# 272-column stores, scores and raw scores in two row tiles in turn, and an earlier mean for the first chunk

## The edit

Four things are done in one diff.

- Stores of raw scores are 272 columns wide (1,088 bytes a row) in place of 267 (1,068); the pitch stays 288.
- The stacks are 64 rows deep a head. Two heads stand in one stack slot: the even one in partitions 0 to 63, the odd one in 64 to 127. `q_stack` holds 3 pairs of heads (before: 3 heads), `k_stack` 2 pairs. Halves of heads are taken in the order even/first, odd/first, even/second, odd/second, and raw groups run three halves ahead, so scores and the raw groups beside them are in different partitions. On TensorE a raw group follows each of the two score matmuls of a step.
- `bd` is kept in four buffers of a half head; keys of the first two heads are loaded in the stage before; the first two quarters of the output are projected and their moments taken inside the loop.
- In the first stage, chunk 0 is loaded before the core's own sequences, the mean is estimated before the own transposes, the high and low part of chunk 0 are made ahead of the later own pairs, and chunk 0 is multiplied right after the first own convolution.

```diff
-STACK = 96
+STACK = 64
-STEP = 6
+STEP = 4
...
+        self.STORED = 272
...
 def load_stack(sp, s, stack, parts, which, slots, head, loaded, only=None):
-    place = head % stack.shape[1]
+    pair, side = divmod(head, 2)
+    place = pair % stack.shape[1]
     for slot, part in enumerate(slots):
+        row = STACK * side + slot
         if only in (None, part):
-            sp.dma_start(stack[slot:STACK:STEP, place, :, :]...
+            sp.dma_start(stack[row:STACK * (side + 1):STEP, place, :, :]...
+
+def tile_rows(head):
+    return slice(STACK * (head % 2), STACK * (head % 2 + 1))
...
         sp.dma_start(w_in[:, :], tok_w).then_inc(w_loaded, 16)
+        load_chunk(0)
         for part in range(2):
...
             if part == 0:
-                load_chunk(0)
+                for i, v in enumerate((tok_b, tok_gamma, tok_beta)):
+                    sp.dma_start(vec[:, i:i + 1], ...).then_inc(vec_loaded, 16)
...
         pe.wait_ge(w_copied, 2)
+        estimate_mean()
         transpose_x(0)
         for n in range(s.PAIRS):
             if n + 1 < s.PAIRS:
                 transpose_x(n + 1)
             convolve(n)
             if n == 0:
-                estimate_mean()
+                add_lags(0, range(SIZES[0]))
...
         turn_edges()
-        add_lags(0, range(SIZES[0]))
...
-        copy_x(0)
-        copy_x(1)
-        copy_y(0)
         act.wait_ge(m_ready, 1)
         nc.scalar.activation(m_rows[:, :], ...).then_inc(m_copied, 1)
...
+        copy_x(0)
+        copy_x(1)
+        high_part(0)
+        copy_y(0)
+        high_part(1)
         for n in range(2, s.PAIRS):
             copy_x(n)
             copy_y(n - 1)
-        high_part(0)
...
+        sum_steps(0, first_sum[:, :], first_summed)
         dve.wait_ge(w_cut, 1)
...
         cut_x(0)
-        sum_steps(0, first_sum[:, :], first_summed)
-        for n in range(1, s.PAIRS):
-            cut_x(n)
+        cut_x(1)
+        low_part(0)
+        sum_steps(0, sums[:, 0, :], summed)
...
+        for n in range(2, s.PAIRS):
+            cut_x(n)
+        low_part(1)
...
+            sp.wait_ge(low_cut[KEYS], s.PAIRS)
+            for head in range(2):
+                load_stack(sp, s, k_stack, parts, KEYS, KEY_SLOTS, head, k_loaded)
...
+        def half_of(m):
+            pair, rest = divmod(m, 4)
+            return 2 * pair + rest % 2, rest // 2
         def step(n):
-            head, rest = divmod(n, s.B)
-            a, pair = divmod(rest, s.PAIRS)
+            head, a = half_of(n // HALF_STEPS)
+            pair = n % HALF_STEPS
...
-                                  [[s.PITCH, s.WROWS], [s.group_step(), s.CHUNK], [1, s.WCOLS]]),
+                                  [[s.PITCH, s.WROWS], [s.group_step(), s.CHUNK], [1, s.STORED]]),
...
+                    if rest in (1, 2) and 2 * pair + rest + 1 < s.H:
+                        load_queries(2 * pair + rest + 1)
+                    if rest == 3 and 2 * pair + 2 < s.H:
+                        load_keys(2 * pair + 2)
+                    if rest == 0:
+                        load_keys(2 * pair + 1)
...
-                nc.tensor.matmul(raw_bank(q)[0:s.WROWS, 0:s.WCOLS + 1], queries,
-                                 p_stack[:, head, window:window + s.WCOLS + 1], start=True, stop=True)\
+                nc.tensor.matmul(raw_bank(q)[0:s.WROWS, 0:s.STORED], queries,
+                                 p_stack[rows, pair, window:window + s.STORED], start=True, stop=True)\
...
             def scores(n):
                 for i, b in enumerate(batches):
                     last = nc.tensor.matmul(s_p[n % 2][0:s.TT, s.TP * i:s.TP * (i + 1)],
-                                            q_stack[:, head % Q_SLOTS, s.TT * a:s.TT * (a + 1), b],
-                                            k_stack[:, head % K_SLOTS, b, :], start=True, stop=True)
-                last.then_inc(s_ready, 1)
+                                            q_stack[rows, pair % Q_SLOTS, s.TT * a:s.TT * (a + 1), b],
+                                            k_stack[rows, pair % K_SLOTS, b, :], start=True, stop=True)
+                    if i == 1:
+                        last.then_inc(s_ready, 1)
+                    if i < len(beside):
+                        raw(beside[i])
...
-                for q in raw_groups(n):
-                    raw(q)
                 if 4 <= n < N + 4:
                     values(n - 4)
...
-            for f in range(1, QUARTERS):
+                if n in MOMENTS_BESIDE:
+                    moments(MOMENTS_BESIDE.index(n))
+            for f in range(len(MOMENTS_BESIDE), QUARTERS):
                 moments(f)
```

More of the change, by code:

```diff
@@ L67, in __init__ @@
         assert self.D == PARTS and self.H * self.DK == self.D and self.T == 252 and self.B == 8 and self.ALL == 64
-        assert self.WROWS == PARTS and self.SHIFT >= 0 and (self.WROWS - 1) * self.PITCH + self.WCOLS <= self.group_step()
+        assert self.WROWS == PARTS and self.SHIFT >= 0 and self.WCOLS <= self.STORED
+        assert (self.WROWS - 1) * self.PITCH + self.STORED <= self.group_step()
     def group_step(self):
@@ L91, in build @@
         biases = sb("biases", [PARTS, 7])
-        p_stack = sb("p_stack", [STACK, s.H, s.PW], F32R)
-        q_stack = sb("q_stack", [STACK, Q_SLOTS, s.TP, s.B], F32R)
-        k_stack = sb("k_stack", [STACK, K_SLOTS, s.B, s.TP], F32R)
+        p_stack = sb("p_stack", [PARTS, s.H // 2, s.PW], F32R)
+        q_stack = sb("q_stack", [PARTS, Q_SLOTS, s.TP, s.B], F32R)
+        k_stack = sb("k_stack", [PARTS, K_SLOTS, s.B, s.TP], F32R)
         with ExitStack() as early:
@@ L104, in build @@
             xn_t = sbm("xn_t", [PARTS, s.PAIRS, s.NP])
-            q_loaded = [semm(f"q_loaded{i}") for i in range(Q_SLOTS)]
-            k_loaded = [semm(f"k_loaded{i}") for i in range(K_SLOTS)]
-            project_block(nc, s, w_heads, biases, ident, eps, y, norm, h_sb, xn_t, parts, v_sb, q_stack, q_loaded)
+            q_loaded = [[semm(f"q_loaded{i}_{j}") for j in range(2)] for i in range(Q_SLOTS)]
+            k_loaded = [[semm(f"k_loaded{i}_{j}") for j in range(2)] for i in range(K_SLOTS)]
+            project_block(nc, s, w_heads, biases, ident, eps, y, norm, h_sb, xn_t, parts, v_sb, q_stack, k_stack, q_loaded,
+                          k_loaded)
             attend_block(nc, s, ident, eps, w_qkv[:, 2, :], bv_rows, wo_sb, bo_rows, xn_t, parts, v_sb, p_stack, q_stack,
@@ L112, in load_stack @@
 def load_stack(sp, s, stack, parts, which, slots, head, loaded, only=None):
-    place = head % stack.shape[1]
+    pair, side = divmod(head, 2)
+    place = pair % stack.shape[1]
     for slot, part in enumerate(slots):
+        row = STACK * side + slot
         if only in (None, part):
-            sp.dma_start(stack[slot:STACK:STEP, place, :, :].rearrange("p x y -> p (x y)").bitcast(F32),
-                         parts[head:PARTS:s.H, which, part, :].bitcast(F32)).then_inc(loaded[place], 16)
+            sp.dma_start(stack[row:STACK * (side + 1):STEP, place, :, :].rearrange("p x y -> p (x y)").bitcast(F32),
+                         parts[head:PARTS:s.H, which, part, :].bitcast(F32)).then_inc(loaded[place][side], 16)
+def tile_rows(head):
+    return slice(STACK * (head % 2), STACK * (head % 2 + 1))
 def opener(nc, ctx):
@@ L186, in stats_block @@
     raw_loaded = [sem(f"raw_loaded{i}") for i in range(SLOTS)]
+    vec_loaded = sem("vec_loaded")
     weights_loaded = sem("weights_loaded")
@@ L256, in _ @@
             if part == 0:
-                load_chunk(0)
+                for i, v in enumerate((tok_b, tok_gamma, tok_beta)):
+                    sp.dma_start(vec[:, i:i + 1], v.rearrange("(p a) -> p a", a=1)).then_inc(vec_loaded, 16)
         sp.dma_start(edge_in[:, :, :].rearrange("p t c -> p (t c)"),
@@ L260, in _ @@
         load_chunk(1)
-        for i, v in enumerate((tok_b, tok_gamma, tok_beta)):
-            sp.dma_start(vec[:, i:i + 1], v.rearrange("(p a) -> p a", a=1)).then_inc(weights_loaded, 16)
         for dst, w in ((w_qkv[:, 0, :], wq), (w_qkv[:, 1, :], wk), (w_qkv[:, 2, :], wv), (wp_sb[:, :], wp),
@@ L280, in _ @@
             for slot, part in enumerate(KEY_SLOTS):
-                sp.dma_start(p_stack[slot:STACK:STEP, head, :].bitcast(F32),
+                row, end = STACK * (head % 2) + slot, STACK * (head % 2 + 1)
+                sp.dma_start(p_stack[row:end:STEP, head // 2, :].bitcast(F32),
                              pos_parts[head:PARTS:s.H, part, :].bitcast(F32)).then_inc(table_placed, 16)
@@ L284, in _ @@
         for part in (HIGH, LOW):
-            row = BIAS_ROW + part
             for head in range(s.H):
-                sp.dma_start(p_stack[row:row + 1, head, :].bitcast(F32), shift_parts[head:head + 1, part, :].bitcast(F32))\
+                row = STACK * (head % 2) + BIAS_ROW + STEP * part
+                sp.dma_start(p_stack[row:row + 1, head // 2, :].bitcast(F32), shift_parts[head:head + 1, part, :].bitcast(F32))\
                   .then_inc(table_placed, 16)
@@ L307, in _ @@
```

(98 more changed lines are left out.)

8 lines of the change are left out of this document (2 added, 6 removed).

## The computation

```python
# x: (64, 256, 128); T = 252 after a convolution of 5 taps
y = conv(x, K) + b
mean, var = moments of y over all sequences and steps
h = relu((y - mean) * (gamma * rsqrt(var + eps)) + beta)

q, k, v = heads(layernorm(h) @ Wq + bq), ...        # 8 heads of 16
p = heads(pos_emb @ Wp + bp)                        # 511 positions
bd = rel_shift((q + bias_v) @ p.T)[..., :T] * scale # "raw scores", then shifted
scores = (q + bias_u) @ k.T * scale + bd
h = h + softmax(scores) @ v @ Wo + bo
return h + layernorm(h)
```

## The kernel as it stood

| | before |
|---|---|
| median of 3 runs | 366.43 us (366.35 to 368.84) |
| profiled execution | 369.9 us, span of its slowest core 368.0 us |
| PE busy in the span | 314.5 us (85%) |
| DVE / ACT / POOL busy | 227.1 / 162.3 / 131.8 us |
| moved by DMA | 53.77 MB, 146 GB/s over the span |

### Its profile

One profiled execution on the slowest core, in us unless ns is written; L12 is line 12 of the kernel. 1 busy time (PEld: TensorE's weight loads), 2 busy tenths in 40 slices (PEclk: granted clock), 3 DMA queues, 4 the chain that ended last, 5 costly groups with the idle time before them and its releaser, 6 DMA issues.

```text
span 368.0 us, 5586 instructions; the slowest of 8 cores (356.3 to 368.0 us)
## 1 busy us (share of the span) xinstructions
PE 314.5 (85%) x1763; PEld 256.8 (70%) x1763; DVE 227.1 (62%) x581; ACT 162.3 (44%) x463; POOL 131.8 (36%) x92
## 2 busy tenths in 40 slices
PE   1939899899999996597574999989989999999970
PEld 1727688688888885455453888768878888888760
DVE  0304997996994004667533677737777777785453
ACT  3122417303030002686262766637767777654523
POOL 0019368116990000415032444424434444454300
PEclk9987999999999998569965999969999999999995
DMA  7830252055011000005999699995999899970004
GB/s 193 264 51 5 67 196 95 0 178 180 0 43 45 4 0 3 1 0 166 252 238 292 201 246 258 269 257 154 227 288 271 250 283 255 269 229 2 0 3 112
DMA packets 44619, 53.77 MB, mean 146 GB/s; under 512 B 4247, under 2 KB 42486, under 8 KB 43182
## 3 DMA queue, kind: packets, MB, share of 16 engines
q1 hardware_dynamic: 44590, 53.41, 53.7%
HBM read 27.76 MB, written 18.53 MB: 126 GB/s over the span
## 4 chain that ended last, share of the span: by engine, by line
PE 32%; DMA 13%; SPq 3%; DVE 2%; ACT 2%; issue 1%; ACTq 0%; DVEq 0%
PE o_p L1093 14%; PE s_p L1051 8%; DMA q_stack<-parts 6%; PE e_p L1075 6%; DMA scratch_scores<-raw_sb 4%; PE raw_p L1041 3%; DMA bd<-scratch_scores 3%; SPq L977 1%; SPq L117 1%; PE raw_p L1105 1%; ACT raw_sb L1147 1%; ACT h_sb L1181 1%; DVE stats L1228 1%; PE raw_p L1112 1%; DVE y L1223 0%
## 5 line engine op out<-in xcount | busy, mean ns | idle before, releaser
L1029 POOL TENSOR_TENSOR e_sb<-e_sb,inverse 128x504 f32<-128x504 f32 x64 | 65.7, 1027 | 107.8 <-DVE inverse L1197 107.8
L364 PE MATMUL gram_p<-x_parts 128*128 128x512 f32 x336 | 83.6, 357 | 2.8 <-DVE x_parts L541 2.8
L364 PEld LDWEIGHTS gram_p<-x_parts 128*128 128x128 f32 x336 | 62.7, 188 | 12.9 <-DVE x_parts L541 3.9
L1154 ACT ACTIVATE e_sb<-x_neg,neg_max 128x252 f32<-128x252 f32 x128 | 63.4, 501 | 17.9 <-DVE neg_max L1207 16.1
L1093 PE MATMUL o_p<-e_t,v_sb 128*32 128x128 f32 x512 | 70.4, 283 | 1.0 <-DVE y L1223 1.0
L1093 PEld LDWEIGHTS o_p<-e_t,v_sb 128*32 128x32 f32 x512 | 52.2, 112 | 11.5 <-issue 4.5
L1207 DVE CUSTOM_DVE_ANT_0 x_neg<-s_p,bd 128x252 f32<-128x252 f32 x128 | 48.3, 415 | 18.1 <-DMA bd<-scratch_scores 12.5
L305 POOL TENSOR_TENSOR x_raw<-x_raw,m_rows 128x3200 f32<-128x3200 f32 (+2 forms) x6 | 39.7, 6626 | 54.5 <-DMA x_raw<-in_x_rest 29.4
L1147 ACT ACTIVATE raw_sb<-raw_p 128x267 f32<-128x267 f32 x112 | 38.1, 391 | 46.2 <-PE raw_p L1041 46.1
L1051 PE MATMUL s_p<-k_stack,q_stack 96*128 96x256 f32 x128 | 48.6, 464 | 3.1 <-DMA k_stack<-parts 2.8
L947 DVE COPY e_t<-e_p 128x512 f32<-128x512 f32 x56 | 38.5, 687 | 15.8 <-PE o_p L1093 14.6
(11 more groups left out here) (172 smaller groups left out, 302.4 us busy)
## 6 DMA issues: line engine op xcount, KB each, us to landing
scratch_scores<-raw_sb SPq DMA_DIRECT2D x32, 534.0 KB, 7.6
bd<-scratch_scores SPq DMA_DIRECT2D x32, 504.0 KB, 7.5
x_raw<-in_x_rest SPq DMA_DIRECT2D x4, 1600.0 KB, 7.8
q_stack<-parts SPq DMA_DIRECT2D x24, 128.0 KB, 6.0
k_stack<-parts SPq DMA_DIRECT2D x24, 128.0 KB, 5.8
x_raw<-in_x_rest SPq DMA_DIRECT2D x1, 1536.0 KB, 15.0
x_in<-in_x_own SPq DMA_DIRECT2D x2, 512.0 KB, 10.7
x_raw<-in_x_rest SPq DMA_DIRECT2D x1, 768.0 KB, 8.9
```

What stands on the lines that cost most here:

```text
L364: nc.tensor.matmul(gram_p[bank][:, 0:2 * lags * s.D], high, data[:, t + lag:t + lag + lags, :, :].rearrange("p t a c -> p (t a c)"), start ...
L1029: nc.gpsimd.tensor_tensor(data, data, inverse[:, n % E_SLOTS, :].unsqueeze(2).to_broadcast([s.TT, 2, s.T]), ALU.mult).then_inc(normed, 1)
L1154: nc.scalar.activation(e_sb[:, n % E_SLOTS, a, 0:s.T], x_neg[:, n % 2, a, :], ACT.Exp, scale=-1.0, bias=neg_max[:, n % 2, a:a + 1], accum_ ...
```

## Forecast, written ahead of the run

The prediction took TensorE (24.97 of 25 us) and the DMA engines (271 GB/s) as both full in the third stage. It summed 366.4 - 6 (first stage) - 9 (third) - 2 (tail) = 349 us, range 338 to 360.

## Timing with the edit

The kernel now needs 3.7% less time.

The changed kernel takes 353.64 us (median of 4 runs, 353.0 to 355.6); its ratio to the kernel before is 0.963, 95% interval 0.957 to 0.969, so 3.7% faster. The ratio is taken against the kernel before as timed beside it: a fourth run makes its median 367.6 us, where the three known before gave 366.4. In some executions the cores of one die show a lower granted clock and a longer time, and the ratios leave these out. The profiled execution took 355.6 us, with a span of 353.8 us on its slowest core (2), against 368.0 us before.

A forecast was written before the change was run, and what follows sets the result against it.

The forecast's parts named there:

- 6 us from the first stage: First stage: two TensorE waits and slow matmuls go, less a later start from loading own sequences behind chunk 0; net 6 us less.
- 9 from the third: Third stage: part of the 9.65 us chain time in a load of queries, plus slack behind the last transfer; 9 us less.
- 2 from the tail: Tail: two of four moments leave the end; 2 us less.
- Queries move ahead, and their wait goes.: Third stage: queries move ahead by a pair of heads, saving part of the 9.65 us the chain spends in their load.
- While raw scores move, DMA has nothing left to give: Third stage: DMA engines full at 271 GB/s, so 21 us of overlap is not kept; wider rows add 2% to stores.
- whole rows could be cheaper, but only as a side case: Third-stage stores: whole 1,088-byte rows could cost less than ragged ones, lifting the limit, to about 338 us; no separate chance given.
- The row tiles may overlap, up to 0.4 us a step.: Third-stage steps: scores (0.68 us) and raw groups (0.51) in separate partitions may overlap, up to 0.4 us a step.
- The slack behind the last transfer is eaten.: Third stage, 320 to 345 us: DMA at 0.37 while TensorE is full; this slack is part of the 9 us.
- both waits: First stage: TensorE's waits of 6.3 us before its third convolution and 1.4 before the first Gram product go, 7.7 us.
- the matmuls behind: First stage: slow matmuls behind the first wait, 30 in 9.26 us against 15 in 3.69 before it; some 1.9 us saved.
- The later start of the own transposes: First stage: own sequences load behind chunk 0, costing 3 us of a later start.
- What it gains early moves the whole stage.: First stage: TensorE is nearly gapless from there to 138 us, so early gains move the whole stage; net 6 us less.

## Looking back

### Why the prediction was right on the whole, and where its steps missed

The kernel went from 366.4 us (367.6 with a fourth run) to 353.6; 349 us was forecast, as 6 us from the first stage, 9 from the third and 2 from the tail. **The main cause of the gain is that the loop of the third stage no longer waits for DMA**: from its first to its last scores it takes 146.0 us in place of 160.9 on the slowest cores, and 145.6 in place of 156.7 on the mean of the eight. On the slowest core TensorE waited 10.1 us there for queries and VectorE 12.5 us for `bd`; after, it is 0 and 3.1. Two parts of the change were each taken back alone. With queries loaded about as late as before, TensorE waited 6.5 us for them again and the loop took 6.5 us longer. With stores 267 columns wide again, the loop took 5.0 us longer, on waits for `bd`. The two need not add up, and the order of halves and the buffers of `bd` were not taken back alone.

The row tiles themselves give little. Some 50 steps with raw groups are shorter by 0.10 us, which makes 5 us of the 19.6 us that the loop lost ahead of its last ten steps; the other 14.6 us are, by this estimate, waits and the low clock around them. The last ten steps take 4.7 us more: 0.14 us each where a step has scores, transposes and values alone, and the rest for two projections that stood in the tail before and for slower residual additions. But the early queries rest on the tiles: with two heads in a slot, the same bytes in a partition hold six heads of queries in place of three.

- *Queries move ahead, and their wait goes.* Right: 10.1 us to 0.
- *While raw scores move, DMA has nothing left to give; whole rows could be cheaper, but only as a side case.* This step failed. Wide stores alone, in the old kernel, brought 0.8% (0.4 to 1.2) and cut the time of all packets from 198 to 188 us, with more bytes; narrow stores cost the changed kernel 5.3 us. So DMA had something left to give. The Trainium skill, page "DMA: Bandwidth & Descriptors", section "How a descriptor splits into AXI transactions", splits a row that starts at a multiple of 256 B into transactions of 256 B and a rest, counted in beats of 32 B. By that, 1,068 and 1,088 bytes are both five transactions and, as an estimate from that page, 34 beats, so for such rows the width would make no difference; the kernels measured here differ, and that decides.
- *The row tiles may overlap, up to 0.4 us a step.* The overlap is real: two scores and two raw groups take the 0.68 us that two scores take alone, and with raw groups moved out from between the scores a step is 2.70 us in place of 2.26. What failed is that the step was priced from a 96-row kernel: stacks of 64 rows make the same step 0.34 us longer before the turns give 0.44 back. The Trainium skill, page "TensorE: Matmul & The Clock Gate", section "Part 3: Packing small matmuls — row/col tiling", says that weight loads overlap running matmuls only where the row groups differ. The trace agrees for the turns, where a raw group starts 0.01 us after a score; the 96-row raw groups of the kernel before, which share rows with the transposes ahead of them, show no such cost: they start 0.36 us after the transposes, 64-row ones 0.58. Why the 64-row ones are later is not shown.
- *The slack behind the last transfer is eaten.* Failed. The last load of `bd` is issued at 324.7 us before and 305.6 after, the last scores come at 342.8 and 330.8: the slack grew from 18 to 25 us.
- *The first stage gives 6 us.* Right on the mean of the eight cores, where the moments come 6.0 us sooner; on the slowest cores it is 4.2 us. Not both waits went: on the slowest core 3.1 us of the 6.3 stayed, and the matmuls behind took 8.7 us in place of 9.3; on cores without the wait they took 7.1. The later start of the own transposes was 2.7 us, forecast as 3.
- *What it gains early moves the whole stage.* Right: with the old first stage put back, the kernel is about 5 us slower. But the sum had no term for the start of the third stage, and this is most of why it came out 4.6 us too far down. The keys that are now loaded ahead of the third stage hold its start (TensorE waits 6.0 us there, before 2.0), which is 3.9 us from the moments to the first raw group. With those keys loaded later the boundary gave its 4 us back, and the loop took most of them again in waits for `bd`. Behind the boundary, 24 raw groups and the value projections run at half the clock and take 15.1 us in place of 11.9, which the sum did not have either.
- *The tail gives 2 us.* From the last scores to the end it is 2.2 us less, but this is no gain of that size: the two projections that left the tail take 1.1 us each in the last steps of the loop, where TensorE has no gap (busy 20.0 of 20 us from 300 to 320 us).

That the sum came so close is in part luck. The third stage gave 11.7 us from its first raw group to its last scores, not by eating the slack, and partly by stores that were priced as a cost; 3.9 us at its start were not in the sum.

### What to carry to other kernels

Where TensorE and DMA both look full, look for the transfers that stand ahead of the one that is waited for: room in a ring of buffers that lets a load go early can be worth more than a faster step (here 6.5 us of wait against 5 us of shorter steps). Price row tiles with the weight loads around them, in the order that will run; here half the depth saved nothing where no matmul of the other tile stood beside it. Count what is issued just ahead of a barrier between stages: six loads of keys held the start of the next stage by 4 us. Work moved out of a tail into a loop without gaps is paid there.

### What the hardware showed that was not expected

- In all six profiles with 64-row stacks the opening of the third stage ran at a granted clock of 0.50 to 0.54 on the slowest core and 0.50 to 0.59 on all cores (mostly 1.2 GHz), TensorE busy 14.3 to 14.6 of about 15 us; in the two with 96-row stacks at 0.96 to 1.00 on the slowest core and 0.73 to 1.00 on all, busy 7.7 of 11 to 12 us. In the changed kernel the clock stayed at 0.50 from 169.7 to 198 us, with TensorE busy for 26.9 of these 28.3 us. The wait of 6 us ahead of it is not the reason: with keys loaded late it was 2.0 us, as in the kernel before, and the clock still 0.54. The width of the raw groups is not the reason either: the old kernel with wide stores has 272 columns too. Which part of the row tiles is, was not tried. If it is the tiles, they lose 3.2 us there and 1.4 in the last ten steps, and win about 5 in the rest of the loop, an estimate from the step lengths above; a kernel with 96-row stacks and all the rest of the change was not tried either.
- Rows of 1,088 bytes cost the DMA engines less than rows of 1,068 at the same pitch of 1,152: 10 us of all engines' time in 17 MB of stores. On the mean of the eight cores the packets' time is 194 and 195 us in the two kernels with narrow stores and 181 to 188 in the six with wide ones. One core by itself is no clean measure: single cores go from 178 to 195 us with wide stores and from 188 to 204 with narrow ones. The rows also stand 1,088 in place of 1,068 bytes apart in the on-chip memory (SBUF) that they are stored from; whether the length, the place where a row ends, or the place where it starts counts was not tried.
